# Layer 0 attention in one pass over the chunks, experts with resident weights, layer 1 projections by channel tile, and both layer norms inside their neighbours

### What is the reference?

```python
xn = layernorm(x)                                   # (8, 4096, 1024)
q, k, v = xn@Wq/4, xn@Wk, xn@Wv                     # 16 heads: 16, 16 and 64 wide
A = tril(q @ k.T)**2                                # phi(x) = outer(x, x): 256 features a head
s = (A @ v) / (A.sum(-1) + 1e-5) @ Wo               # as a recurrence over chunks: S += phi(k).T v
g = silu(sum_top2(w_e * (gelu(xn@W1[e] + b1[e]) @ W2[e] + b2[e])))   # 8 experts, all computed, 512 wide
x = x + s*g
xn = layernorm(x)
q, k, v = [silu(causal_conv4(xn@W)) for W in (Wq, Wk, Wv)]   # 8 heads: 128, 128, 256; q, k normed
beta = 2*sigmoid(xn@Wb); alpha = exp(-exp(A_log)*softplus(xn@Wa + dt))
state = alpha*(state - beta*(state k)k') + beta*v k'; o = state q    # token by token
s = (rmsnorm(o) * silu(xn@Wg)) @ Wo
g = silu(two_blocks(xn))    # windowed attention and a gated MLP (1024 to 2*2730 to 1024), twice
x = x + s*g
```

### Which lines change?

The layer norms lose their stages: the first is done in the layer 0 attention as its tiles come in, the second in the experts as their tiles are finished. The layer 0 attention goes once over 32 chunks of 128 tokens, with all 16 heads in each chunk and four chunks at different steps at the same time. Its features are the 128 products of a head's 16 values with themselves at distances 0 to 7 around the ring, plus 8 at distance 8, instead of 256; they are transposed on TensorE, and the state stays in PSUM. The weights of all 8 experts stay in SBUF; the tokens go in 8 windows of 512, the next expert's first matmuls before the second ones of the expert before. The projections take tiles of 128 channels by 512 tokens through four banks, with the gate's tiles between them; one tap of the convolution goes to ScalarE, two to VectorE and one to GpSimd, the norms of eight heads are taken at once, and k and v are stored by token as well, so that the recurrence loads them without a transposing DMA. The output projection transposes on TensorE and streams 128 tokens at a time. The weights are laid out and rounded to bf16 on the host. The recurrence's arithmetic and the last part are not touched.

Of the diff, the order of TensorE's work in the new stages and the main operations of the other engines (a is the chunk that is projected, c the one attended, t the one transposed, o the one put out):

```diff
+def emit_l0attn(b: Bld, x_src, xn_dst, s0_dst):
...
+    qkT = [sb(f"qkT{i}", 640, BF16) for i in range(2)]
+    qx = sb("qx", 2048, BF16)
+    fT = sb("fT", 2048, BF16)
+    As = sb("As", 2048, BF16)
+    Ss = [sb(f"Ss{i}", 1040, BF16) for i in range(2)]
...
+    Ab = [b.psum2(f"a0_A{i}", [128, 512], F32, ctx) for i in range(2)]
+    Ob = b.psum2("a0_O", [128, 512], F32, ctx)
+    Rb = b.psum2("a0_R", [128, 512], F32, ctx)
+    Xb = b.psum2("a0_X", [128, 1024], BF16, ctx)
...
+    def pairs(q):
+        one = q[:].rearrange("p (h one x) -> p h one x", h=H, one=1)[:, :, :, 0:16].broadcast_to([128, H, 8, 16])
+        base = q[:]
+        two = bass.AP(base.tensor, base.offset, [list(base.ap[0]), [24, H], [1, 8], [1, 16]])
+        return one, two
...
+                eng.wait_ge(ac_p.sem, ac_p.at(3 * a + part))
+            w = wqk if part == 0 else wv
+            for kc in range(8):
+                w0 = 512 * kc if part == 0 else 1024 * kc + 512 * (part - 1)
+                inst = nc.tensor.matmul(Rb[:], xT[a % 2][:, 128 * kc:128 * (kc + 1)], w[:, w0:w0 + 512],
+                                        start=(kc == 0), stop=(kc == 7))
+            inst.then_inc(pe_p.sem, 1)
...
+            nc.tensor.matmul(Ab[g % 2][:], qkT[c % 2][:, 256 + 128 * (g // 2):384 + 128 * (g // 2)],
+                             qx[:, 512 * g:512 * (g + 1)], start=True, stop=True).then_inc(pe_a.sem, 1)
...
+            for i in range(8):
+                inst = nc.tensor.transpose(Xb[:, 128 * i:128 * (i + 1)],
+                                           fq[c % 2][:, 1024 * hf + 128 * i:1024 * hf + 128 * (i + 1)], identb[:])
+            inst.then_inc(pe_f.sem, 1)
...
+                nc.tensor.matmul(Ob[:, 0:260], qkT[c % 2][:, 512:640], S8[c % 2][:, 260 * g:260 * (g + 1)],
+                                 start=True, stop=False, skip_group_check=True)
+            for hh in range(4):
+                h = 4 * g + hh
+                inst = nc.tensor.matmul(Ob[:, 65 * hh:65 * hh + 65], As[:, 128 * h:128 * (h + 1)],
+                                        vr[c % 2][:, 65 * h:65 * h + 65], start=(c == 0), stop=(c == 0),
+                                        skip_group_check=True)
+                if c > 0:
+                    inst = nc.tensor.matmul(Ob[:, 65 * hh:65 * hh + 65], fT[:, 128 * h:128 * (h + 1)],
+                                            Ss[c % 2][:, 65 * h:65 * h + 65], start=False, stop=True,
+                                            skip_group_check=True)
+            inst.then_inc(pe_o.sem, 1)
...
+        for n in range(NT + 3):
+            a, c, t, o = n, n - 1, n - 2, n - 3
+            if a < NT:
+                eng.wait_ge(dv_xn.sem, dv_xn.at(a + 1))
+                if a > 0:
+                    eng.wait_ge(ac_qt.sem, ac_qt.at(a))
+                for kc in range(8):
+                    inst = nc.tensor.transpose(Xb[:, 128 * kc:128 * (kc + 1)], xnb[a % 2][:, 128 * kc:128 * (kc + 1)], identb[:])
+                inst.then_inc(pe_tx.sem, 1)
+            if 0 <= c < NT:
+                scores(c, 0)
+                scores(c, 1)
+            if 0 <= o < NT:
+                wout(o, 0)
+            if 0 <= c < NT:
+                feats(c, 0)
+            if a < NT:
+                project(a, 0)
+            if 0 <= c < NT:
+                feats(c, 1)
+                attend(c, 0)
+            if a < NT:
+                project(a, 1)
+            if 0 <= c < NT:
...
+            if 0 <= c < NT:
+                attend(c, 1)
+            if a < NT:
+                project(a, 2)
+            if 0 <= c < NT:
+                attend(c, 2)
+            if 0 <= o < NT:
+                wout(o, 1)
+            if 0 <= c < NT:
+                attend(c, 3)
+            if a < NT:
...
+                for i in range(4):
+                    nc.tensor.transpose(Xb[:, 128 * i:128 * (i + 1)], qk[a % 2][:, 128 * i:128 * (i + 1)], identb[:])
+                nc.tensor.transpose(Xb[:, 512:640], fq8[a % 2][:], identb[:]).then_inc(pe_tq.sem, 1)
...
+                for h in range(H):
+                    s, s0 = shead(h)
+                    nc.tensor.matmul(s[:, s0:s0 + 65], fk[c % 2][:, 128 * h:128 * (h + 1)], vr[c % 2][:, 65 * h:65 * h + 65],
+                                     start=False, stop=True, skip_group_check=True)
...
+                eng.wait_ge(pe_o.sem, pe_o.at(4 * c))
+            eng.activation(fT[:, 1024 * hf:1024 * (hf + 1)], Xb[:], AF.Copy).then_inc(ac_f.sem, 1)
...
+            eng.tensor_scalar(xnb[q % 2][:], xin[q % 3][:], mv[:, 0:1], rs[q % 2][:, 0:1],
+                              ALU.subtract, ALU.mult).then_inc(dv_xn.sem, 1)
...
+            eng.tensor_scalar(zp[:].rearrange("p (h one) -> p h one", one=1), o3[:, :, 64:65], 1e-5, None, ALU.add).then_inc(dv_z.sem, 1)
+            eng.wait_ge(dv_z.sem, dv_z.at(k + 1))
+            eng.reciprocal(rec[:], zp[:]).then_inc(dv_rec.sem, 1)
...
+            eng.tensor_tensor(osb[c % 2][:, 256 * g:256 * (g + 1)].rearrange("p (h x) -> p h x", h=4), o3[:, :, 0:64],
+                              rec[:].rearrange("p (h one) -> p h one", one=1).broadcast_to([128, 4, 64]),
+                              ALU.mult).then_inc(dv_o.sem, 1)
...
+                for blk in range(2):
+                    inst = eng.tensor_tensor(
+                        qx[:, 1024 * blk:1024 * (blk + 1)].rearrange("p (h t) -> p h t", h=8),
+                        qkT[c % 2][:, 128 * blk:128 * (blk + 1)].rearrange("p (one t) -> p one t", one=1).broadcast_to([128, 8, 128]),
+                        hmask[:].rearrange("p (h one) -> p h one", one=1).broadcast_to([128, 8, 128]), ALU.mult)
+                inst.then_inc(dv_qx.sem, 1)
...
+                one, two = pairs(qe)
+                eng.tensor_tensor(fq[a % 2][:].rearrange("p (h d i) -> p h d i", h=H, d=8), one, two, ALU.mult)
...
+            if 0 <= c < NT:
+                divide(c, 1)
+                divide(c, 2)
+                divide(c, 3)
...
+            v = As[:, 512 * g:512 * (g + 1)].rearrange("p (h t) -> p h t", h=4)
+            eng.affine_select(v, v, [[0, 4], [1, 128]], ALU.is_ge, 0.0, base=0, channel_multiplier=-1).then_inc(po_m.sem, 1)
...
+                eng.tensor_tensor(fk[a % 2][:].rearrange("p (h d i) -> p h d i", h=H, d=8), one, two, ALU.mult).then_inc(po_fk.sem, 1)
...
+def emit_moe(b: Bld, xn_bf, x_src, s_src, x1_dst, xn1_dst, xn1f_dst):
...
+    w1 = [sb(f"w1_{e}", 8 * 512, BF16) for e in range(8)]
+    w2 = [sb(f"w2_{e}", 4 * 1024, BF16) for e in range(8)]
+    xT = [sb(f"xT{i}", 8 * 512, BF16) for i in range(2)]
+    hb = [sb(f"h{i}", 4 * 512, BF16) for i in range(2)]
+    acc = [sb(f"acc{j}", 1024) for j in range(4)]
...
+    Ab = [b.psum2(f"m0_A{i}", [128, 512], F32, ctx) for i in range(2)]
+    Yb = [b.psum2(f"m0_Y{i}", [128, 512], F32, ctx) for i in range(4)]
...
+                if k >= 2:
+                    eng.wait_ge(ac_h.sem, ac_h.at(k - 1))
+                for kc in range(8):
+                    inst = nc.tensor.matmul(Ab[k % 2][:], w1[e][:, 512 * kc + 128 * m:512 * kc + 128 * (m + 1)],
+                                            xT[w % 2][:, 512 * kc:512 * (kc + 1)], start=(kc == 0), stop=(kc == 7))
+                inst.then_inc(pe_a.sem, 1)
...
+                    if e == 0:
...
+                        nc.tensor.matmul(Zb[:], wT[0:40, 128 * j:128 * (j + 1)], b2[0:40, 512 * h:512 * (h + 1)],
+                                         start=True, stop=True).then_inc(pe_z.sem, 1)
...
+                    for kc in range(4):
+                        inst = nc.tensor.matmul(Yb[k % 4][:], hb[i % 2][:, 512 * kc + 128 * j:512 * kc + 128 * (j + 1)],
+                                                w2[e][:, 1024 * kc + 512 * h:1024 * kc + 512 * (h + 1)],
+                                                start=(kc == 0), stop=(kc == 3))
...
+        for i in range(NI + 1):
+            if i < NI:
+                first(i)
+            if i == 0:
+                turn(0)
+            if i >= 1:
+                second(i - 1)
+                w, e = divmod(i - 1, 8)
+                if e == 4 and w + 1 < NW:
+                    route(w + 1)
+                if e == 6 and w + 1 < NW:
+                    turn(w + 1)
...
+                    eng.scalar_tensor_tensor(acc[j][:, hs], Yb[k % 4][:], wt[w % 2][:, 8 * j + e:8 * j + e + 1], acc[j][:, hs],
+                                             ALU.mult, ALU.add).then_inc(dv_y.sem, 1)
...
+                    mix(4 * w + j)
+                    if j >= 1:
+                        norm(4 * w + j - 1)
...
-                eng.dma_start(kt[j][:], k_d[:, 128 * c:128 * (c + 1)], transpose=True).then_inc(l_k[j].sem, 16)
+                eng.dma_start(kt[j][:], kt_d[128 * c:128 * (c + 1), :]).then_inc(l_k[j].sem, 16)
...
+def emit_l1proj(b: Bld, xn_bf, q_d, k_d, kt_d, vt_d, gs_d, gbuf, bbuf):
...
+    xT = [sb(f"xT{i}", 8 * 512, BF16) for i in range(2)]
+    raw = [sb(f"raw{i}", 515) for i in range(3)]
+    ya = [sb(f"ya{i}", 512) for i in range(3)]
...
```

(189 more changed lines are left out.)

1874 lines of the change are left out of this document (1007 added, 867 removed).

### Where does the old version spend its time?

The page is one execution under the profiler, slowest core; times in us unless marked ns, Lnnn a source line. Parts: engine busy times, 40 slices in busy tenths (PEclk is TensorE's granted clock), DMA queues, the critical chain, the costliest instruction groups (busy, mean ns, idle before and its releaser), DMA issues.

```text
span 14496.0 us, 146295 instructions; the slowest of 8 cores (14379.5 to 14496.0 us)
## 1 busy us (share of the span) xinstructions
PE 7369.4 (51%) x45800; PEld 3454.4 (24%) x45800; DVE 5708.7 (39%) x11321; ACT 2799.5 (19%) x5585; POOL 1943.0 (13%) x2377
## 2 busy tenths in 40 slices
PE   1113122131156876213434343468864578987799
PEld 0111111111112222000101011146651243433344
DVE  5443443434432333623232332335550253335343
ACT  0111101111101111012221212134440161116111
POOL 0110110101100000000000000024540131114111
PEclk9555555555567988656666566689987899999899
DMA  3102012121123334430000000035433233233422
GB/s 103 26 21 50 21 28 40 21 47 21 21 47 76 70 53 82 139 63 11 28 9 30 9 19 19 14 78 96 92 68 74 72 103 105 63 78 84 135 90 83
DMA packets 936218, 827.89 MB, mean 57 GB/s; under 512 B 640212, under 2 KB 766708, under 8 KB 930868
## 3 DMA queue, kind: packets, MB, share of 16 engines
q1 hardware_dynamic: 821300, 539.23, 15.6%
q0 software_dynamic: 110720, 244.70, 6.9%
q10 hardware_dynamic: 3456, 34.60, 0.7%
HBM read 483.41 MB, written 268.97 MB: 52 GB/s over the span
## 4 chain that ended last, share of the span: by engine, by line
PE 43%; DVE 25%; issue 10%; DMA 8%; ACT 7%; SPq 4%; DVEq 1%; POOL 0%; another core or an unknown queue 0%; ACTq 0%; POOLq 0%; PEldq 0%
PE fm_A L2424 4%; PE fm_G L2430 4%; PE a_psQ L1689 4%; DVE a_rrow L923 3%; PE fm_Y L2446 3%; PE a_psW L1694 3%; DVE a_phs L822 2%; PE moe_psC L546 2%; PE moe_psD L546 2%; PE moe_psB L529 2%; DMA a_phqf<-a_phq 2%; PE moe_psA L529 2%; DMA a_phq<-a_phs 2%; PE c_P L1287 1%; PE a_psQ L1815 1%
## 5 line engine op out<-in xcount | busy, mean ns | idle before, releaser
L836 POOL TENSOR_TENSOR a_phkt<-a_qk 128x256 bf16<-128x256 bf16 x512 | 376.2, 767 | 3193.0 <-ACTq L185 2985.0
L875 PE MATMUL a_psM<-a_qf,a_kf 16*128 16x128 bf16 x512 | 142.6, 279 | 1149.7 <-DMA a_phqf<-a_phq 1149.7
L2424 PE MATMUL fm_A<-fm_hT,fm_w 128*128 128x512 bf16 x2816 | 668.5, 380 | 26.6 <-DVE fm_mid L2508 24.8
L2430 PE MATMUL fm_G<-fm_hT,fm_w 128*128 128x512 bf16 x2816 | 666.4, 379 | 0.0
L2446 PE MATMUL fm_Y<-fm_w,fm_mid 128*128 128x512 bf16 x2816 | 617.3, 379 | 0.0
L897 PE MATMUL a_psBC<-a_rrowbf,a_ones 1*64 1x128 bf16 x512 | 143.2, 280 | 922.6 <-DVE a_rrowbf L924 922.6
L2508 DVE SCALAR_TENSOR_TENSOR fm_mid<-fm_A,fm_b,fm_gl 128x512 bf16<-128x512 f32 x352 | 263.3, 749 | 737.3 <-ACT fm_gl L2463 735.6
L822 DVE TENSOR_TENSOR a_phs<-a_qk 128x256 bf16<-128x256 bf16 x512 | 390.0, 829 | 404.9 <-ACTq L185 404.6
L885 PE MATMUL a_psO<-a_mt,a_v 128*65 128x128 bf16 x512 | 147.0, 287 | 791.1 <-DVE a_mt L919 791.1
L923 DVE RECIPROCAL a_rrow<-a_rrow 1x128 f32<-1x128 f32 x512 | 481.6, 941 | 55.1 <-DVE a_rrow L921 3.2
L2463 ACT ACTIVATE fm_gl<-fm_G,fm_b 128x512 bf16<-128x512 f32 x352 | 242.0, 688 | 1236.4 <-PE fm_G L2430 1236.4
(11 more groups left out here) (367 smaller groups left out, 16819.4 us busy)
## 6 DMA issues: line engine op xcount, KB each, us to landing
moe_w<-l_w POOLq DMA_DIRECT2D x64, 1024.0 KB, 14.3
ln_x<-x SPq DMA_DIRECT2D x64, 512.0 KB, 3.2
a_phq<-a_phs SPq DMA_DIRECT2D x64, 512.0 KB, 3.5
f_xattp<-fa_xr SPq DMA_DIRECT2D x64, 512.0 KB, 3.8
fm_hx<-f_xattp SPq DMA_DIRECT2D x128, 256.0 KB, 4.2
fm_ur<-f_xattp SPq DMA_DIRECT2D x64, 512.0 KB, 5.7
fm_w<-f_w ACTq DMA_DIRECT2D x22, 1024.0 KB, 23.6
s<-a_s POOLq DMA_DIRECT2D x32, 512.0 KB, 2.9
```

The costliest lines, as they stand in the source:

```text
L836: inst = eng.tensor_tensor(phk_tok[:, 256 * i:256 * (i + 1)].rearrange("p (i j) -> p i j", i=16), in0, in1, ALU.mult)
L2424: inst = nc.tensor.matmul(Ab[k % 2][:], w1[:, 2048 * pc + 128 * kc:2048 * pc + 128 * (kc + 1)], hT[:, 512 * kc:512 * (kc + 1)], start=(kc ...
L2430: inst = nc.tensor.matmul(Gb[k % 2][:], w1[:, 2048 * pc + 1024 + 128 * kc:2048 * pc + 1024 + 128 * (kc + 1)], hT[:, 512 * kc:512 * (kc + 1 ...
```

### What were the times without the change?

| | |
|---|---|
| time, median of 3 (lowest to highest) | 14403.97 us (14398.82 to 14726.83) |
| profiled execution, time; span of its slowest core | 14497.51 us; 14496.0 us |
| TensorE busy | 7369.4 us, 51% |
| VectorE busy | 5708.7 us, 39% |
| ScalarE busy | 2799.5 us, 19% |
| GpSimd busy | 1943.0 us, 13% |
| HBM read, written | 483.41 MB, 268.97 MB |
| chain that ended last, by engine | TensorE 43%, VectorE 25%, issue 10%, DMA 8%, ScalarE 7% |

### Did it help?

The edit saved 46.5% of the run time.

The changed kernel takes 7724.49 us (median of 4 runs, 7663.37 to 8275.84) for 14565.4 us of the kernel before, timed beside it (14398.82 to 14732.25). In the run of 8275.84 us the cores of one die had a granted clock of 0.81 for 0.92; such runs, of either kernel, are left out of the ratio, which is 0.535 with a 95% interval of 0.5274 to 0.5425. The profiled execution took 7695.63 us, on a core whose span is 7693 us.

The account below looks back on a forecast made before the run. Serial waits, with no engine full, bound the old stages; the busiest engine should pace the new ones. Attention 900, experts 1080, projections 1020, output projection 360, recurrence 1320 and last stage 3041 sum to 7720 us, in 7350 to 8250.

Parts of the forecast that it names:

- The busiest engine should set the pace in the new stages: New stages: with nearly all the serial waits removed and several tiles in flight, the busiest engine paces; 7720 us in all.
- layer 0 attention with its norm: Layer 0 attention, 32 chunks: about 26 us a chunk with waits, 900 us for 190 + 3975 before.
- experts with layer norm 1: Experts: 8 windows of 520 matmuls, 986 us; with start and router 1080 us for 1795 + 245 before.
- projections: Layer 1 projections: 8 windows of 416 matmuls, 850 us with transposes; with GpSimd close to TensorE, 1020 for 3370 us.
- recurrence and output projection: Recurrence unchanged at 1320 us; output projection, 32 chunks of 9 us and the weights, 360 us for 550.
- last part: Last stage, not touched by the change: 3041 us, unchanged.
- TensorE's 17 us a chunk: Layer 0 attention: 44 wide matmuls, 37 transposes and small products are some 17 us of TensorE a chunk.
- The single projection bank: Layer 0 attention: it and the chain through the feature transposes add waits, within about 26 us a chunk.
- close to TensorE: Projections: GpSimd's two operations a tile come close to TensorE's time, so 1020 us rather than 850.
- The way in which it was to end not faster: New stages: short buffers leave engines waiting at half clock, 14,400 us with DRAM contention; within 2% 0.01, slower 0.01.
- the 400 us for contention for DRAM: Not-faster case: contention for DRAM by eight cores adds the last 400 us, from 14,000 to 14,400 us.

Follow-up runs that it names:

- the kernel with plain loads: The new kernel with the transposing token-tile loads of experts, projections and last part replaced by plain loads of the same bytes: 7661.55 us.

### Why was the prediction right, and which of its terms were not?

**The main cause.** The kernel went from 14565 to 7724 us because TensorE no longer stands still through most of its layer 0 attention, its experts and its layer 1 projections, which have 3397, 868 and 2242 of the 6803 us saved in the profiled executions. The two largest gains have different causes. In the attention it is fewer and cheaper steps: before, 512 rounds, one for each head and chunk, came 4.4 us apart, with some 16 us more each of the 64 times that a head began in a segment (its feature products, the trip through DRAM, a load of ScalarE's function table); now 32 chunks carry all 16 heads. Run one chunk at a time with the same instructions, the new attention takes 37.6 us a chunk and 1240 us, for 4165 before; overlapping the chunks brings 22.6 us and 768. So 2925 us come from the steps and 472 from overlap. In the projections it is the reverse: one tile at a time, the new ones take 3235 us for 3370 before, and 1120 with tiles in flight. So 135 us come from the steps and 2115 from overlap. Overlap was measured by taking it away from the new kernel, and the share of the steps is the rest; for the projections that holds at the new tile of 512 tokens, half as wide as the old one. The experts were not taken apart by a run: by the windows, 350 of their 868 us are TensorE's shorter busy time (1290 us at a clock of 0.82, now 940 at 0.91) and 518 are time in which it stood still, 245 of them the layer norm that was a stage of its own.

**"The busiest engine should set the pace in the new stages."** This held for the experts, where TensorE is busy 940 of 1172 us. In the projections the pace is GpSimd's, though TensorE is busier (891 us for 837): GpSimd's two operations and the waits between them come to more than TensorE's time for a tile, and with its product left out the 256 tiles took 949.6 us for 1049.3. In the attention no engine is full: TensorE works 16.9 of the 22.6 us of a chunk (the prediction priced it at 17), and the rest is the path from the state sums through ScalarE and VectorE to the next scores, some 5 us without TensorE, with a granted clock at the lower level for the matmuls behind it.

**The sum was met because the terms erred both ways.** Two were 132 us too high, three 92, 108 and 36 too low, the last (the unchanged last part) for no reason that was looked into; that they cancel to 27 us is luck. In us, predicted and measured in the profiled execution:

| | predicted | measured |
|---|---|---|
| layer 0 attention with its norm | 900 | 768 |
| experts with layer norm 1 | 1080 | 1172 |
| projections | 1020 | 1128 |
| recurrence and output projection | 1680 | 1548 |
| last part | 3041 | 3077 |
| sum | 7720 | 7693 |

- Attention, 132 too much. TensorE's 17 us a chunk were right; the other 9 of the 26 predicted were 5.7. The products were priced from old ones, at 767 ns for 256 columns. The new ones take 1.29 us for 2048 columns on VectorE and 3.60 on GpSimd, so VectorE needs 10.7 us a chunk and GpSimd 7.6, not 12 to 20. The old price was also one of two engines at work side by side: eight such products on GpSimd and eight on VectorE ran from 2036.7 to 2042.9 us, and the fastest of all took 611 and 425 ns. The single projection bank, put down as a source of waits, cost TensorE about 25 us in all over 27 chunks.
- Experts, 92 too little, though the matmuls were cheaper than priced: 32 of them take 6.91 us, 216 ns each for 237, so 520 in 8 windows are 899 us. What was too small is the waiting, 94 us predicted with the router and 232 measured: 66 us until the first matmul, 40 us of combining and norm at the end, and some 17 us at each of seven window boundaries, by the one looked at (TensorE busy 26.0 of 42.6 us while VectorE combined and normed the window before). In the 66 us all eight experts' weights are on the way, at 287 GB/s, and the first matmul waits for a 4 KB table of the router, queued behind the transposing loads of the first tokens, four of which take 11 to 14 us each; with loads that don't transpose in their place it still waits 46 us, for that table.
- Projections, 108 too little. GpSimd was said to come "close to TensorE"; its product of 512 columns takes 1.93 us and its sum 1.34, with 0.35 between them, 3.6 us a tile for the 3.5 in which TensorE is busy (891 us for 256). But 256 tiles at 3.6 are 927 us, and they took 1049: GpSimd also waits some 138 us for VectorE's part of a tile. The stage's first loads and its end add 41 and 37 us.
- Recurrence and output projection, 132 too much. The recurrence's matmuls run as before (1185 us from first to last of the largest group before, 1173 after). What shrank is the stretch from the recurrence's last store to the first output matmul, 93 us before and 37 now, and the output projection itself, 511 and 250 us, with TensorE at work in 282 and 249 of them. The prediction counted some 60 us of loading the output weights, before 10905 us, as recurrence that stays, and priced an output chunk at 9 us where it took 7.8.

**The way in which it was to end not faster**, engines that wait for each other as before, was sized at 2400, 2100 and 4600 us for the attention, the experts and the projections. With one chunk and one tile at a time the first and the last took 1240 and 3235, so with both the kernel would have come to about 10,250 us (7662, the kernel with plain loads, + 472 + 2115: a sum of the two runs and not a run), far from 14,400. The experts were not run so, and the 400 us for contention for DRAM in that sum are shown by no run.

### What carries over to other kernels?

Before a stage of many short steps is rebuilt, count its rounds and its time on the path apart: where a round handles one head, making rounds fewer and cheaper paid most (2925 of 3397 us here), and where the tiles were already wide, keeping several in flight did (2115 of 2242 us). Price a matmul and an elementwise operation from a row with the same shape and access pattern, and look at what ran beside it: a price for each column from other products, with both engines at work, was too high here by 1.7 on GpSimd and by nearly 5 on VectorE. And look at which engine then paces the stage: a helper that does two small operations a tile on GpSimd can be that engine.

### What did the runs show that was not expected?

A product with innermost stride 1 was far cheaper on VectorE than one with a broadcast innermost: the new features take 1.29 us for 2048 bf16 columns, 0.63 ns each, the masked queries, whose mask is broadcast innermost, 1.22 us for 1024, 1.19 ns each. The Trainium skill, page "VectorE: DVE Perf Modes", section "What auto-detection actually checks", says that the engine takes a mode of two elements a cycle for a product of two tensors if every tensor is 16-bit with step 1 or -1. The trace agrees: a column costs nearly twice as much where the mask has step 0.

VectorE and GpSimd held each other up. With both started on their feature products at once (the attention run one chunk at a time), a VectorE product of 128 columns took 3.62 us instead of 0.22 and ended when GpSimd's long one did (start us, us, engine, what):

```profile
605.32 1.29 DVE L766 TENSOR_TENSOR a_fq<-a_qe 128x2048 bf16<-128x2048 bf16 x1
605.55 4.52 POOL L814 TENSOR_TENSOR a_fk<-a_ke 128x2048 bf16<-128x2048 bf16 x1 [0.15 <-POOL a_ke L811]
606.53 3.62 DVE L768 TENSOR_TENSOR a_fq<-a_qk 128x128 bf16<-128x128 bf16 x1
```

GpSimd's product in its turn took 4.52 us for the usual 3.60, 0.92 more, where VectorE's first product ran on for 1.06 us. So in these rows each seems to have waited until the other's instruction had ended. TensorE had work until 609.3 us and went on at 610.3, so this cost the chunk about 1 us. The Trainium skill, page "GPSIMD Engine Reference", section "1. Specifications", says that GpSimd's SBUF interfaces are shared with VectorE, with contention for VectorE instructions with two SBUF inputs or in a mode that uses two ports. The trace agrees: both inputs of these products lie in SBUF, while in the new kernel a VectorE product with one input in PSUM took its usual 0.43 us (305.89 us) beside GpSimd's of 3.60.

On GpSimd an operation with one tensor input was dearer than one with two: the product by a scalar column took 1.93 us on the mean and 2.04 on the median for 512 f32 columns, the sum of two tensors 1.34 and 1.27. With little else running (the projections run one tile at a time) the medians were the same, 2.04 and 1.26.
